# TensorE's program of an expert quarter as one body for each block count, chosen by a tree of tests

## The edit

TensorE's program alone changes. In quarters 0 to 2 of an expert everything (two units, transposes, second product, two units) becomes one body for each block count from 1 to 5, and `branch_on_size` picks it by a tree of tests. In quarter 3, where the units belong to the next expert, the units keep `for_each_size`, and the second product gets such a tree. The block count and the first block of the second expert of a pair are loaded (and summed) in quarter 1 of the first, and those of the next pair's first expert in quarter 1 of the second; the loop's start loads two values in place of three, and the second expert's start none.

```diff
--- before.py
+++ after.py
@@ -406,6 +406,17 @@
                 with eng.If(n == k):
                     work(k)
 
+        def branch_on_size(eng, n, sizes, work):
+
+            if len(sizes) == 1:
+                work(sizes[0])
+                return
+            low, high = sizes[:len(sizes) // 2], sizes[len(sizes) // 2:]
+            with eng.If(n > low[-1]):
+                branch_on_size(eng, n, high, work)
+            with eng.Else():
+                branch_on_size(eng, n, low, work)
+
         def blocks_of(eng, e, shift=0):
 
             return eng.value_load(plan[0:1, bass.ds(e + shift, 1)], min_val=0, max_val=NB)
@@ -1568,54 +1579,74 @@
                 for j in range(UNITS):
                     unit(0, 0, 0, j, k, False)
             for_each_size(pe, n0, first_units)
+            sizes = list(range(1, NB + 1))
             with pe.Fori(0, NE // 2) as it:
+                n_of, first_of = [blocks_of(pe, it * 2)], [blocks_before(pe, it * 2)]
                 for odd in range(2):
-                    e = it * 2 + odd
-                    n, first = blocks_of(pe, e), blocks_before(pe, e)
-                    n_next, first_next = blocks_of(pe, e, 1), first + n
+                    n, first = n_of[odd], first_of[odd]
+
+                    def units(w, at, first_unit, js, k, fresh):
+                        for j in js:
+                            unit(at, w, first_unit, j, k, fresh and j == 0)
+
+                    def down(fq, b):
+
+                        if fq == 0:
+                            pe.wait_ge(y_added, beyond(first))
+                        for j in range(UNITS):
+                            last = three(oacc[b], hidT[fq % 2], W2[fq % 2],
+                                         lambda z: z[:, j, b * P:(b + 1) * P], lambda z: z[:, j, :],
+                                         fq == 0 and j == 0, fq == FQ - 1 and j == UNITS - 1)
+                        if fq == FQ - 1:
+                            last.then_inc(down_full, 1)
+
                     for fq in range(FQ):
                         nth = it * (2 * FQ) + (odd * FQ + fq)
-                        ends = fq == FQ - 1
-                        n_up = n_next if ends else n
                         first_unit = it * (2 * FQ * UNITS) + (odd * FQ + fq + 1) * UNITS
-
-                        def units(js):
-
-                            def made(k):
-                                if js[0] == 0:
-                                    pe.wait_ge(w1_ready, nth + 2)
-                                    if ends:
-                                        pe.wait_ge(hBT_ready, first_next + k)
-                                for j in js:
-                                    unit(1 - odd if ends else odd, (fq + 1) % 2, first_unit, j, k, ends and j == 0)
-                            for_each_size(pe, n_up, made)
-
-                        def down(b):
-
-                            if fq == 0:
-                                pe.wait_ge(y_added, beyond(first))
-                            for j in range(UNITS):
-                                last = three(oacc[b], hidT[fq % 2], W2[fq % 2],
-                                             lambda z: z[:, j, b * P:(b + 1) * P], lambda z: z[:, j, :],
-                                             fq == 0 and j == 0, ends and j == UNITS - 1)
-                            if ends:
-                                last.then_inc(down_full, 1)
 
                         def if_block(j):
                             if j is not None:
-                                with pe.If(n_next > j):
-                                    prepare(first_next, j)
+                                with pe.If(n_of[odd + 1] > j):
+                                    prepare(first_of[odd + 1], j)
+
+                        def products_ready():
+                            pe.wait_ge(w2_ready, nth + 1)
+                            pe.wait_ge(hid_ready, first_unit)
 
                         at = PREPARE[fq]
-                        units((0, 1))
-                        if_block(at[0])
-                        pe.wait_ge(w2_ready, nth + 1)
-                        pe.wait_ge(hid_ready, first_unit)
-                        for b in range(NB):
-                            per_block(pe, n, b, down)
-                        if_block(at[1])
-                        units((2, 3))
-                        if_block(at[2])
+                        if fq < FQ - 1:
+                            if fq == 1:
+                                n_of.append(blocks_of(pe, it * 2, odd + 1))
+                                first_of.append(first + n)
+
+                            def quarter(k):
+                                pe.wait_ge(w1_ready, nth + 2)
+                                units((fq + 1) % 2, odd, first_unit, (0, 1), k, False)
+                                if_block(at[0])
+                                products_ready()
+                                for b in range(k):
+                                    down(fq, b)
+                                if_block(at[1])
+                                units((fq + 1) % 2, odd, first_unit, (2, 3), k, False)
+                                if_block(at[2])
+                            branch_on_size(pe, n, sizes, quarter)
+                            continue
+
+                        def next_first(k):
+                            pe.wait_ge(w1_ready, nth + 2)
+                            pe.wait_ge(hBT_ready, first_of[odd + 1] + k)
+                            units((fq + 1) % 2, 1 - odd, first_unit, (0, 1), k, True)
+
+                        def next_rest(k):
+                            units((fq + 1) % 2, 1 - odd, first_unit, (2, 3), k, False)
+
+                        def last_products(k):
+                            for b in range(k):
+                                down(fq, b)
+                        for_each_size(pe, n_of[odd + 1], next_first)
+                        products_ready()
+                        branch_on_size(pe, n, sizes, last_products)
+                        for_each_size(pe, n_of[odd + 1], next_rest)
 
 
 # ---- launch: one core; inputs and outputs as the reference has them ----
```

## The computation

```python
def _L0_ffn_ref(h, gate_w, gate_b, w1, b1, w2, b2):
    B, L, D, F_FF, E = (4, 1024, 512, 2048, 8)
    capacity = max(1, math.ceil(CAPACITY_FACTOR * (T * TOP_K / E)))   # T = 4096 tokens, capacity 640
    x = h.reshape(T, Dh)
    probs = jax.nn.softmax(x @ gate_w.T + gate_b, axis=-1)
    idx = jnp.argmax(probs, axis=-1)
    top_prob = jnp.max(probs, axis=-1)
    one_hot = jax.nn.one_hot(idx, E, dtype=jnp.int32)
    pos = jnp.take_along_axis(jnp.cumsum(one_hot, axis=0), idx[:, None], axis=1)[:, 0] - 1
    keep = pos < capacity
    safe_pos = jnp.where(keep, pos, 0)
    buf = jnp.zeros((E, capacity, Dh), dtype=x.dtype)
    buf = buf.at[idx, safe_pos].add(x * keep[:, None].astype(x.dtype))
    hdn = jax.nn.relu(jnp.einsum('ecd,edf->ecf', buf, w1) + b1[:, None, :])
    eout = jnp.einsum('ecf,efd->ecd', hdn, w2) + b2[:, None, :]
    gathered = eout[idx, safe_pos]
    return (gathered * (top_prob * keep.astype(x.dtype))[:, None]).reshape(Bh, Lh, Dh)

x = x + jnp.tanh(g_xattn[0]) * _L0_xattn_ref(_layernorm(x, axis=-1), ctx_1024, ...)
x = x + jnp.tanh(g_ffn[0]) * _L0_ffn_ref(_layernorm(x, axis=-1), ...)
```

## The kernel as it stood

| | |
|---|---|
| median of 3 runs | 1270.52 us (1267.97 to 1270.58) |
| profiled execution | 1270.41 us, span 1268.7 us |
| TensorE matmul busy | 1129.5 us (89% of the span), 6864 instructions |
| TensorE weight load busy | 1022.2 us (81%) |
| VectorE, ScalarE, GpSimd busy | 660.7, 519.4, 475.4 us |
| mean granted TensorE clock | 0.942 |
| chain that ended last | PE 81%, issue 7%, DVE 5%, ACT 3% |

### One profiled run, no edit

One profiled execution on the slowest core, in us unless ns is written; L12 is line 12 of the kernel. 1 busy time (PEld: TensorE's weight loads), 2 busy tenths in 40 slices (PEclk: granted clock), 3 DMA queues, 4 the chain that ended last, 5 costly groups with the idle time before them and its releaser, 6 DMA issues.

```text
span 1268.7 us, 21221 instructions
## 1 busy us (share of the span) xinstructions
PE 1129.5 (89%) x6864; PEld 1022.2 (81%) x6865; DVE 660.7 (52%) x1188; ACT 519.4 (41%) x795; POOL 475.4 (37%) x429
## 2 busy tenths in 40 slices
PE   6879999999999988469988799988899999987885
PEld 5679999999999987348877689877799889976774
DVE  5667777778777854323264513364423362253552
ACT  3455566655566642224235223325224323223331
POOL 2155666666666663401233211143211132131342
PEclk9989999999999997669999889999899999998898
DMA  9901212211122211052435242164231242224330
GB/s 320 379 7 51 84 74 83 94 68 67 63 83 73 73 41 40 33 193 68 135 102 195 102 152 68 69 211 151 84 121 69 68 156 84 98 92 160 137 123 16
DMA packets 66652, 136.03 MB, mean 107 GB/s; under 512 B 4165, under 2 KB 4433, under 8 KB 66445
## 3 DMA queue, kind: packets, MB, share of 16 engines
q1 hardware_dynamic: 60677, 120.03, 27.4%
q0 software_dynamic: 4720, 12.83, 2.7%
q10 hardware_dynamic: 1048, 0.45, 0.1%
HBM read 101.51 MB, written 34.49 MB: 107 GB/s over the span
## 4 chain that ended last, share of the span: by engine, by line
PE 81%; issue 7%; DVE 5%; ACT 3%; DMA 2%; POOL 2%; SPq 0%; DVEq 0%; ACTq 0%; POOLq 0%
PE sc L1362 12%; PE sc L1364 12%; PE sc L1363 12%; PE acc L1362 11%; PE acc L1363 11%; PE acc L1364 11%; PE tp L1384 3%; PE sc L1404 1%; DMA raw_w<-in_L_xattn_out_w_dram 1%; PE tp L1419 1%; PE tp L1545 1%; PE tp L1453 1%; ACT ctxTh L777 1%; PE tp L1364 1%; PE tp L1363 1%
## 5 line engine op out<-in xcount | busy, mean ns | idle before, releaser
L866 ACT ACTIVATE hid<-sc,b1T 128x320 f32<-128x320 f32 (+2 forms) x176 | 91.9, 523 | 402.6 <-PE sc L1364 345.7
L659 POOL TENSOR_TENSOR W20l<-raw_w,W20h 128x2048 fp32r<-128x2048 f32 x16 | 76.8, 4800 | 258.7 <-ACT W20h L838 258.7
L659 POOL TENSOR_TENSOR W21l<-raw_w,W21h 128x2048 fp32r<-128x2048 f32 x16 | 76.7, 4791 | 249.5 <-ACT W21h L838 249.5
L1237 DVE CAST hidT1h<-hid 128x256 fp32r<-128x256 f32 (+2 forms) x64 | 32.5, 508 | 207.5 <-ACT hid L866 204.8
L583 POOL TENSOR_TENSOR s<-s,mx 128x1232 f32<-128x1232 f32 x32 | 72.3, 2263 | 41.2 <-DVE mx L1058 41.0
L1362 PE MATMUL sc<-hBT0l,W11h 128*128 128x320 f32 (+2 forms) x192 | 65.7, 342 | 22.2 <-issue 22.2
L1237 DVE CAST hidT0h<-hid 128x256 fp32r<-128x256 f32 (+2 forms) x64 | 27.6, 432 | 109.3 <-ACT hid L866 107.1
L592 POOL TENSOR_TENSOR s<-s,rden 128x1232 f32<-128x1232 f32 x32 | 72.1, 2253 | 28.6 <-DVE rden L1107 28.6
L1362 PE MATMUL acc<-xnTl,WqTh 128*128 128x256 f32 x256 | 74.8, 292 | 3.3 <-DVE xnTl L1115 3.3
L1362 PE MATMUL sc<-hBT0l,W10h 128*128 128x320 f32 (+2 forms) x192 | 65.2, 339 | 12.4 <-issue 10.9
L1364 PE MATMUL acc<-xnTh,WqTh 128*128 128x256 f32 x256 | 72.3, 283 | 0.0
(11 more groups left out here) (242 smaller groups left out, 3732.2 us busy)
## 6 DMA issues: line engine op xcount, KB each, us to landing
raw_w<-in_L_ffn_w_dram SPq DMA_DIRECT2D x64, 1024.0 KB, 5.1
dispatched_rows<-row SPq DMA_DIRECT2D x1, 10320.0 KB, 41.2
xr<-dispatched_rows SPq DMA_DIRECT2D x7, 1290.0 KB, 8.2
x_in<-in_x_dram SPq DMA_DIRECT2D x16, 512.0 KB, 4.7
row<-in_x_dram SPq DMA_DIRECT2D x16, 512.0 KB, 3.6
out_dram<-row SPq DMA_DIRECT2D x16, 512.0 KB, 2.8
raw_w<-in_L_xattn_Wkv_w_dram SPq DMA_DIRECT2D x2, 1024.0 KB, 13.3
b2b<-in_L_ffn_b_dram SPq DMA_DIRECT2D x8, 256.0 KB, 4.0
```

The lines of the kernel that those rows point to most:

```text
L659: pool.tensor_tensor(W2[i][1][:, :, :], raw2[i][:, :, :], W2[i][0][:, :, :].bitcast(F32), ALU.subtract).then_inc(w2_ready, 1)
L866: act.activation(dst, up_out(j, k, h), ACT.Relu, bias=b1T[:, bass.ds(col + j, 1)]).then_inc(hid_made, 2 // parts_of(k))
L1237: dve.tensor_copy(hi, hid_of(j, k)).then_inc(hid_hi, 1)
```

## Measured

New time over old: 1.0632, so slower.

| | median | ratio to before, 95% interval |
|---|---|---|
| before | 1267.97 us (5 runs) | |
| changed | 1344.61 us (5 runs) | 1.0632 (1.0604 to 1.0661) |

The change makes the kernel 77 us slower. First the page of the kernel after: the span, the engines' busy time, the two instruction queues (packets, MB, share), and the chain by engine.

A forecast was written before the change was run, and what follows sets the result against it. TensorE was taken to bound the expert loop, its idle time ahead of matmuls put down mostly to issue. 16 us removed against 36 us added for long jumps gave 20 us slower, 1290 us, range 1248 to 1340.

The forecast's parts named there:

- the late waits of two-block experts: Waits of 4.62 us at 703 and 2.89 us at 672 in a two-block expert, read as program pages that came late.
- the price of the long jump: Between quarters, one long jump over some 40 KB behind queued matmuls: 1.5 us for each of 24 quarters, 36 us added.
- The third: Assumption that a long jump forward costs a third of the jump back's 4.5 us over its loads.
- The 4.5 us of the jump back over its loads: At the loop's jump back, the cost beyond its three register loads, put at about 4.5 us.
- 1 us for each of three loads: At the loop's jump back, waits were to be perhaps 1 us shorter each for one load less.
- more than a quarter: TensorE's program was forecast a quarter longer, with products written 15 times a quarter instead of 5.
- Late pages halved by the change: In the expert loop, perhaps half of the 18 us of waits for late program pages was to be removed.
- The clock: Granted clock, 0.92 in two-block stretches against 0.98 to 1.00, was to come back if the faster case held.
- the other side: Faster case: long jumps find their page in time, late pages vanish and the clock recovers, 1248 us; chance of faster 0.34.
- The loads: Register loads: about 1 us for each of four odd experts in mid-pair, and 3 us at the loop's end, removed.
- The tests: About twelve tests of a quarter removed, said to be hidden behind queued matmuls.

## Looking back

### Why the prediction was wrong

**The measured outcome and its cause.** The changed kernel takes 1344.6 us against 1268.0, because TensorE waits for pages of its own program where a quarter's path crosses the bodies of the other block counts. Before, skipped code lay in small pieces between pieces that run, 12 to 15 KB between two quarters of an expert of five or two blocks; now 40 KB (five blocks) to 51 KB (two blocks) lie between two quarters that run. Waits before matmuls that nothing else explains grew from 45.3 to 104.4 us in the expert phase, and the same matmuls took 25.5 us more (663.9 against 638.4, granted clock 0.91 against 0.95). That the crossing alone does this was shown without the change: 41 KB of matmuls that never run, behind three quarters of each expert of the kernel before, skipped by one jump, cost 124 us; the same behind four short jumps 203 us. Between quarters of five-block experts, where the work around is the same, nothing was waited for over 12 KB, at most 2.1 us over 40, and 4.1 to 5.6 us over 53. The records of the queue that brings TensorE's program show the waits being filled: a wait of 11.60 us ahead of a two-block quarter with four jumps holds three pages that start one after the other, 3 to 4 us apart, and the same wait with one jump, 5.78 us, holds two that start together.

**The bottleneck: right.** The prediction put TensorE's own issue on the path that sets the end, and read the late waits of two-block experts as late pages. Writing the kernel before for the three block counts that occur took q8 from 103 to 75 pages in the phase, the issue waits from 45.3 to 16.2 us, and the time from 1261.5 to 1221.9 us.

**The direction: right; the size: wrong.** 20 us slower was forecast, 77 were measured, and 1344.6 lies above the range's end of 1340. The term that failed is the price of the long jump, put at a third of that of the loop's jump back: 1.5 us for each of 24 quarters, 36 us. Measured, the change without its gain from the register loads costs 87 us, 3.6 us for each of the 24 (1344.6 us, against 1257.2 with the new place of the loads alone), of which 2.4 us are waits for issue (104.4 against 47.3 in sum) and the rest mostly matmul time. One jump over 41 KB put into the kernel before cost 124/24, or 5.2 us of time, clock and all, as much as a jump back of the loop. The third came from no row, and it was too low because two-block experts, whose short matmuls hide least, wait 1.9 to 6.2 us at the start of a quarter, and five-block ones 0 to 2.1 us between their quarters.

Two of the figures under that term were off too. The 4.5 us of the jump back over its loads don't go with 1 us for each of three loads: the three waits are 6.05 us in the mean, which would leave 3. And the program grows by more than a quarter: a quarter of an expert has 468 matmuls of units and second product in place of 348, a third more, and the transposes in five copies come on top.

**Late pages halved by the change: wrong in sum.** 8 to 9 us of 18 were to come back, on the idea that straight bodies need fewer skips (away from the jump back the waits were 23.6 of the 41.8 us; which of them make the 18 was not said). The two waits that were read as late pages did go: 2.89 us in the middle of a two-block expert's units, and 4.62 us ahead of the next expert's first units, where 0.67 us behind ScalarE is left. But 3.89, 5.99 and 3.70 us stand at the starts of the same expert's quarters in their place. From the wait ahead of that expert's quarter 0 to the wait at the loop's jump back, before and after (us, TensorE busy and instructions, granted clock, DMA share, GB/s):

```profile
653.61:725.49 71.88, 61.14 (x356) 0.93 0.45 155
```
```profile
671.03:749.46 78.43, 63.28 (x357) 0.89 0.41 137
```

The same work takes 6.6 us longer, 2.1 of them in matmul time.

**The clock: left out of the sum.** It was named only as what the other side might win, and the 1.00 set there against 0.92 stands in none of the rows named, which show 0.98. Matmul time grew by 25.5 us with the granted clock at 0.91 in place of 0.95, a third of the loss.

**The loads: about the right size, partly in another place.** They were to give about 7 us (3 at the loop's starts, 4 at the second experts). Alone they gave 10 us, with an interval of 0.3% to 1.3% of 1267 us. The waits at the jump back hardly changed in that run, 5.20, 5.87 and 7.88 us against 5.29, 5.92 and 6.95, so the 3 us aren't there. At the starts of the four second experts the kernel before waits 1.88, 1.63, 1.52 and 1.51 us, and with the loads moved there is no wait at these four: 6.5 us.

**The tests: as said, hidden.** Replacing the tree by a list of tests made the changed kernel 106 us slower, but it also brought 138 pages where the tree brought 121, one after the other. In the kernel before, written for three block counts alone, with a list of three tests for each group of units and 75 pages, one wait for issue inside a pass is left, 1.8 us. So a list of tests doesn't show where the pages are at hand.

**The rule of the Trainium skill.** The Trainium skill ("Runtime: NRT & Kernel Launch", Instruction fetch mechanics) says that a taken branch to a target outside the pages already at hand stalls until it has been fetched. The traces agree: the waits of 11.60 and 5.78 us ahead of the same quarter, with four jumps and with one, end only when the last of three and of two pages has come. It would be wrong to read it as a charge on the length of one jump: four jumps of 10 KB over the same 41 KB were 80 us dearer than a single one, which brought 48 added pages, some two at a time, where the four brought 60 one by one.

**What stays open.** How far ahead pages are brought was not measured, nor by itself how much of a wait the matmuls already queued hide. The distances of the crossings are worked out from 128 bytes a matmul, without the tests, the waits and the transposes (up to 12 in a body) between them.

### What to carry to other kernels

Code that is skipped is paid for where the engine must cross it: with bodies for several sizes in a loop, count the bytes between the end of one body that runs and the start of the next, at 128 bytes a matmul with its weight load, and keep them to about 20 KB: here 21 KB between five-block quarters cost nothing in five of six places, and 25 KB behind a two-block expert cost 3.7 to 4.6 us. Factor the bodies so that copies don't multiply (5 copies of the second product, not 15), drop sizes that can't occur, and prefer several small skips with work between them to one long skip; but where there is no work between, one jump is better than several. The count of packets of 16.4 KB on the engine's instruction queue, and "issue" waits at the start of a body, show the matter at once.

### What the runs showed of the hardware

Program that never runs can cost more than a tenth of the time: 24 blocks of 320 matmuls, 2.5 pages each, cost 124 us with one jump over each and 203 us with four. Splitting a jump over dead code into four, which adds three tests and no byte of matmuls, cost 80 us: the pages brought in addition went from 48 to 60, and they came one after the other, 3 to 4 us from start to start while TensorE stood idle, where a single long jump got two at once. And moving register loads away from the seam between two experts gave 10 us.
